# Moving five kinds of work to other slots of an attention turn, in three attention layers

## What was changed

Only the tables change. In the causal layers b and c, ScalarE copies the stacked q out of PSUM in slot 12 and the turned norm in slot 13, where it was the other way round. In layer a TensorE stacks q in slot 12 (was 14) and projects the output in slot 14 (was 15), with their copy and their sum. In layer c VectorE takes the statistics of the output in slot 6 (was 9), GpSimd makes the scale from them in slot 7 (was 11), and its sum for the residual goes from slot 7 to 11.

```diff
-    "copy_x": 4, ..., "copy_k": 10, "copy_norm": 12, "copy_q": 13, "in_norm": 11, "norm_out": 13,
-    "shift": None, "shift_now": 14, "split_lo": 7, "divide": 8, "in_stats": 5, "add_out": 15, "out_stats": 9,
-    "in_rstd": 7, "in_scale": 13, "out_rstd": 11, "add_bias": 11}
+    "copy_x": 4, ..., "copy_k": 10, "copy_norm": 13, "copy_q": 12, "in_norm": 11, "norm_out": 13,
+    "shift": None, "shift_now": 14, "split_lo": 7, "divide": 8, "in_stats": 5, "add_out": 15, "out_stats": 6,
+    "in_rstd": 7, "in_scale": 13, "out_rstd": 7, "add_bias": 11}
 SLOTS_FULL = {**SLOTS, ...
-              "stack_k": 8, "copy_k": 8, "turn_norm": 11, "copy_norm": 11, "stack_q": 14, "copy_q": 14, "project_out": 15, "add_out": 15,
+              "stack_k": 8, "copy_k": 8, "turn_norm": 11, "copy_norm": 11, "stack_q": 12, "copy_q": 12, "project_out": 14, "add_out": 14,
               "out_stats": 9, "out_rstd": 10, "norm_out": 12, "add_bias": 2}
-POOL_C = {"more": 1, "gather": (3, 5, 9, 15), "residual": 7, "rstd": 14}
+POOL_C = {"more": 1, "gather": (3, 5, 9, 15), "residual": 11, "rstd": 14}
```

More of the change, by code:

```diff
@@ L286 @@
     "project_out": 15,
-    "copy_x": 4, "copy_v": 5, "copy_out": 5, "copy_hi": 6, "copy_k": 10, "copy_norm": 12, "copy_q": 13, "in_norm": 11, "norm_out": 13,
-    "shift": None, "shift_now": 14, "split_lo": 7, "divide": 8, "in_stats": 5, "add_out": 15, "out_stats": 9,
-    "in_rstd": 7, "in_scale": 13, "out_rstd": 11, "add_bias": 11}
+    "copy_x": 4, "copy_v": 5, "copy_out": 5, "copy_hi": 6, "copy_k": 10, "copy_norm": 13, "copy_q": 12, "in_norm": 11, "norm_out": 13,
+    "shift": None, "shift_now": 14, "split_lo": 7, "divide": 8, "in_stats": 5, "add_out": 15, "out_stats": 6,
+    "in_rstd": 7, "in_scale": 13, "out_rstd": 7, "add_bias": 11}
 SLOTS_FULL = {**SLOTS, "max": tuple(range(16)), "weigh": (9, 13, 2, 5), "turn_max": 1, "turn_max_now": None, "shift": 1, "shift_now": None,
               "turn_x": 1, "copy_x": 1, "project_qk": 4, "copy_hi": 4, "split_lo": 5, "turn_out": 6, "divide": 6, "project_v": 7, "copy_v": 7,
-              "stack_k": 8, "copy_k": 8, "turn_norm": 11, "copy_norm": 11, "stack_q": 14, "copy_q": 14, "project_out": 15, "add_out": 15,
+              "stack_k": 8, "copy_k": 8, "turn_norm": 11, "copy_norm": 11, "stack_q": 12, "copy_q": 12, "project_out": 14, "add_out": 14,
               "out_stats": 9, "out_rstd": 10, "norm_out": 12, "add_bias": 2}
 ROUTE = {"stats": 13, "rstd": 14, "norm": 15, "turn": 1, "logits": 3, "rank": 3, "place": 10, "index": 11, "send": (15, 3, 5, 9)}
-POOL_C = {"more": 1, "gather": (3, 5, 9, 15), "residual": 7, "rstd": 14}
+POOL_C = {"more": 1, "gather": (3, 5, 9, 15), "residual": 11, "rstd": 14}
 def stack_rows(hd):
```

## The program it belongs to

```python
x = layernorm(x + attn_a(x))            # layer a: 16 heads of 4, no mask, uses the left 64 columns
# block 0's second half: layer b, then 8 experts, top 2
h = x + attn_b(layernorm(x, w1, b1))    # layer b: 16 heads of 8, causal
x = layernorm(x + h + moe(layernorm(h, w2, b2)))
x = layernorm(x + attn_c(x))            # layer c: 16 heads of 8, causal, biases
x = layernorm(x + routed_experts(x))    # 16 experts, top 4, and a shared one
# every attention: softmax(q k' / scale) v, then a projection by Wo and a bias
```

## The kernel as it stood

| what | value |
|---|---|
| time, median of 3 runs | 1548.14 us (1547.28 to 1550.44) |
| the profiled execution's own time, and its span | 1544.62 us, 1542.9 us |
| busy in the span | PE 86%, VectorE (DVE) 71%, PE weight loads 64%, ScalarE (ACT) 57%, GpSimd (POOL) 40% |
| 60 to 300 us, layer a | PE busy 232.00 us of 240.00, DVE 191.43, ACT 175.97, PE clock 1.00 |
| 360 to 540 us, layer b | PE busy 171.43 us of 180.00, DVE 138.98, ACT 125.50, PE clock 1.00 |
| 810 to 1080 us, layer c and the end of the stage before it | PE busy 218.60 us of 270.00, DVE 178.50, ACT 152.71, PE clock 0.91 |

### Its profile

How to read it: one execution, slowest core, us unless ns; L and a number is a source line. 1 busy time by engine, 2 the same in 40 slices (tenths; PEclk the granted TensorE clock), 3 DMA queues, 4 the chain that set the end, 5 groups by cost and what they waited for, 6 DMA issues and landing times. The chain is left out here.

```text
span 1542.9 us, 31014 instructions
## 1 busy us (share of the span) xinstructions
PE 1331.5 (86%) x9379; PEld 980.2 (64%) x9441; DVE 1092.6 (71%) x2509; ACT 873.9 (57%) x1702; POOL 609.9 (40%) x1169
## 2 busy tenths in 40 slices
PE   4899999989999999449999279999999379999997
PEld 2677777667777777336776157777777256666664
DVE  2788878756787777449999167777775177777775
ACT  1577777766776666337777046666666333333331
POOL 5011111235677777734433637777764200000000
PEclk9999999999999999769999589999999689999999
DMA  6343332122222221134443322222210300001000
GB/s 208 92 132 96 99 103 71 42 49 49 56 63 62 61 57 48 38 101 129 151 140 110 102 65 59 64 63 63 62 43 22 124 24 1 21 28 34 16 14 14
DMA packets 113935, 107.12 MB, mean 69 GB/s; under 512 B 21328, under 2 KB 93712, under 8 KB 113552
## 3 DMA queue, kind: packets, MB, share of 16 engines
q1 hardware_dynamic: 105600, 89.89, 21.1%
q0 software_dynamic: 4672, 11.54, 2.4%
q10 hardware_dynamic: 3536, 4.15, 0.8%
HBM read 47.20 MB, written 37.36 MB: 55 GB/s over the span
## 5 line engine op out<-in xcount | busy, mean ns | idle before, releaser
L988 DVE TENSOR_REDUCE ab_neg_max<-ab_ps_max 128x2 f32<-128x512 f32 (+1 forms) x448 | 298.0, 686 | 102.4 <-PE ab_ps_max L679 63.4
L858 ACT ACTIVATE ab_probs<-ab_ps_exp 128x512 f32<-128x512 f32 (+1 forms) x512 | 270.9, 543 | 133.0 <-PE ab_ps_exp L661 67.9
L679 PE MATMUL ab_ps_max<-k_blocks,ab_q_stack 128*128 128x512 f32 x448 | 216.5, 486 | 26.7 <-DMA k_blocks<-ab_k_stack 15.5
L661 PE MATMUL ab_ps_exp<-ab_q_shift,k_blocks 128*128 128x256 f32 x768 | 202.5, 321 | 0.4 <-ACT ab_probs L858 0.4
L1563 ACT ACTIVATE e_hidden<-e_ps_h 128x512 f32<-128x512 f32 (+1 forms) x104 | 62.1, 597 | 180.6 <-PE e_ps_h L1449 158.1
L988 DVE TENSOR_REDUCE c_neg_max<-c_ps_max 128x2 f32<-128x512 f32 (+1 forms) x192 | 128.7, 685 | 49.9 <-remote 23.6
L661 PEld LDWEIGHTS ab_ps_exp<-ab_q_shift,k_blocks 128*128 128x128 f32 x768 | 144.9, 192 | 12.3 <-ACT ab_probs L858 1.4
L858 ACT ACTIVATE c_probs<-c_ps_exp 128x384 f32<-128x384 f32 x256 | 121.7, 490 | 54.0 <-PE c_ps_exp L659 50.7
L679 PEld LDWEIGHTS ab_ps_max<-k_blocks,ab_q_stack 128*128 128x128 f32 x448 | 86.4, 194 | 69.5 <-DVE ab_neg_max L988 45.8
L1426 POOL TENSOR_TENSOR e_rstd<-e_var_eps,e_neg_half 128x4 f32<-128x4 f32 x8 | 8.1, 1010 | 307.2 <-DVE e_var_eps L1642 307.2
L1477 PE MATMUL e_ps_y<-e_scaled,e_w_out 128*128 128x512 f32 (+1 forms) x208 | 107.4, 599 | 10.4 <-DVE e_scaled L1774 10.4
(11 more groups left out here) (339 smaller groups left out, 3515.8 us busy)
## 6 DMA issues: line engine op xcount, KB each, us to landing
routing_slots_x<-ab_zeros SPq DMA_DIRECT2D x64, 284.0 KB, 3.2
e_w_raw<-in_r_weights SPq DMA_DIRECT2D x23, 514.5 KB, 4.2
k_blocks<-ab_k_stack SPq DMA_DIRECT2D x64, 128.0 KB, 2.6
k_blocks<-c_k_stack SPq DMA_DIRECT2D x64, 128.0 KB, 2.5
e_x_in<-routing_slots_x SPq DMA_DIRECT2D x23, 256.0 KB, 2.6
routing_slots_y<-e_y_rows SPq DMA_DIRECT2D x23, 256.0 KB, 2.0
k_blocks<-ab_k_stack SPq DMA_DIRECT2D x128, 32.0 KB, 2.0
after_stage<-ab_y_out SPq DMA_DIRECT2D x32, 128.0 KB, 2.1
```

The lines of the kernel that those rows point to most:

```text
L661: ins = pe.matmul(bank[:, kt * S:kt * S + S], keys, m.q_shift[:, b.r, G, :], start=(kt == 0), stop=True, skip_group_check=True)
L679: ins = pe.matmul(bank, queries, blocks, start=True, stop=not causal, skip_group_check=True)
L858: act.activation(m.probs[:, h, 0:b.layer.EW], ps_exp[:, h % 2, 0:b.layer.EW], ACT.Exp, scale=SCALE).then_inc(exp_done, 1)
L988: dve.tensor_reduce(m.neg_max[:, qt, GH * G + heads.start:GH * G + heads.stop], ps_max[:, n % 2, :].rearrange("p (h k) -> p h k", h=nh), A ...
```

## Measured

New time over old: 0.9961, so close to no change.

The changed kernel takes 1542.73 us (median of 8 runs, 1539.47 to 1545.59) against 1548.12 us before (8 runs, 1546.59 to 1550.68): a ratio of 0.9961, with a 95% interval of 0.9947 to 0.9975. It is faster, by 5.4 us in the medians, whose own quotient is 0.9965. One launch of the kernel before, in the last series of runs, took 7037.32 us; it is in no ratio. The profiled execution has a span of 1541.5 us, only 1.4 us under the one of before; that one was a quick one (1544.62 us of its own, under all eight times).

The account below looks back on a forecast made before the run. PE was taken to bound the kernel where the change acts: 1548 - 8 (copy waits) - 1 (layer c's statistics) = 1539 us, layer a 0; likeliest 1540.5 us, since waits seldom return in full, range 1532 to 1548 us.

Parts of the forecast that it names:

- The main cause: Layers b and c: copying q before slot 13's exponential removes PE's waits for it, 0.5 us each.
- The exponential that it pushes back is not missed: Layers b and c, slot 13: the exponential is wanted only behind the eight transposes, which take 1.06 us.
- 8 us back, half of 16 us of waits: Layers b and c: up to 16 us of PE's waits for the copy of q can go; 8 us counted.
- the two reasons given for the half: Layers b and c: the maxima's rows will end part of the waits instead; PE's later waits grow when it comes sooner.
- 1 us for taking the output statistics of layer c sooner: Layer c, statistics from slot 9 to 6: 1 us back from about 7 us of PE's waits for the maxima.
- 0 us for layer a: Layer a: PE's work is the same with little idle time, so its new order counts 0.
- The feared loss: Layer c: slot 6 statistics delay low parts, division and stacking of k, 0.7 us in 16 turns; 1552 us; slower 0.13.

## Afterwards

### Why the prediction was right in its sum and wrong in one step

The forecast was 1540.5 us (1532 to 1548) and faster; 1542.73 us was measured.

- **The main cause, right.** The forecast said that in the two causal layers TensorE waits for ScalarE's copy of the stacked q before it turns the maxima, and that copying q ahead of one exponential removes this wait. With nothing but the two copies swapped the kernel took 1542.24 us, 0.9957 of before, against 0.9961 for the whole change. The swap is the main cause of the gain. In that kernel layer c's wait for the copy fell from 5.7 us in 15 turns to 1.2 us in one, and three of its turns took 55.94 us instead of 57.09 us, 0.38 us less each.
- **"The exponential that it pushes back is not missed", wrong in layer b.** The forecast looked only at when TensorE wants the PSUM bank of that exponential back, behind the eight transposes. GpSimd's causal mask waits for the same exponential, and in GpSimd's queue the scale of the routing norm stands behind the mask. The exponential came 0.81 us later and so did everything behind it, down to TensorE's turning of the normed rows. At that turning TensorE waited 6.0 us in ten turns, where it had waited 3.7 us in eleven for q. Ten turns of layer b went from 194.16 to 196.70 us. This is shown by a kernel with the whole change in which GpSimd did 0.72 us of other work in the gap before that mask instead of between mask and scale: both waits were gone, the ten turns took 192.16 us, and the kernel 1538.52 us, 0.9924 of before. With the scale put ahead of the mask instead, GpSimd stood for VectorE's statistics, TensorE then waited 4.9 us for masks, and nothing was gained (0.9962).
- **8 us back, half of 16 us of waits: too much, and wrong in its parts.** With the two copies swapped alone the medians differ by 6.0 us, of which the turns show 4.0 us. The forecast took an even wait of 0.5 us a turn in both layers and 8 us for layer c. Layer c had 5.7 us, 1.2 us of it in a single turn, where it stayed. In layer b three early turns had 4.2 us and eleven later ones 3.7 us. What came back with the change was as uneven: three of layer b's first turns, before anything is routed, gained 3.5 us (63.56 to 60.05 us), ten behind them lost 2.5 us, and 15 turns of layer c gained 3.0 us (270.81 to 267.86 us), 3.9 us in all. That the forecast came within 2.2 us is in part luck: it discounted the waits by half for other reasons, and layer b's loss, which it did not foresee, took a part of that half; without this loss, in the kernel with the 0.72 us of work moved, the medians differ by 11.65 us. Of the two reasons given for the half, one did not come: the maxima's rows ended a wait of 0.2 us in one turn of layer c. The other did: TensorE came sooner to its next need and waited 2.1 us in two turns of layer c for the blocks of k (0.2 us before). With layer b's swap taken out and all else of the change kept, the kernel took 0.9968 of before, which cannot be told from the change: in layer b the swap's gain and loss roughly cancel.
- **1 us for taking the output statistics of layer c sooner, right in size and in another place.** It was to come out of TensorE's waits for the maxima. Moved alone the statistics left those waits as they were (8.3 us against 7.8 us) and layer c's turns too (57.05 against 57.09 us for three). What they shortened is the end of the layer, from its last turn to the next stage: 12.53 us instead of 13.64 us, and 12.48 us with the whole change. There VectorE waited, before the change, for ScalarE's norm of the last output but one; its scale now comes sooner, and VectorE waits for TensorE only. That kernel took 0.9979 of before, with an interval of 0.9965 to 0.9993. With the 3.9 us of the turns that makes 5.1 us of the 5.4 us between the medians.
- **0 us for layer a, right.** Its new order alone gave 1.0004 of before (0.9986 to 1.0022).
- **The feared loss**, statistics that hold up the stacking of k in layer c, came, with the statistics moved alone, as 1.2 us of waits for the copy of the stacked k against 0.5 us before, and cost the turns nothing.

The Trainium skill, "TensorE: Matmul & The Clock Gate", section "Architectural detail: the array is 16× 32×32, not 1× 128×128", calls the queues of ScalarE and VectorE strict FIFOs, and GpSimd's a strict FIFO within each of its cores. The traces agree: in one turn of layer b, a delay of 0.81 us at the exponential on ScalarE arrives at the mask and at the scale behind it in GpSimd's queue as 0.83 us each, and at the rows, ScalarE again, as 0.84 us.

### What to carry to other kernels

When an instruction is put ahead of another on an in-order engine, list everybody who waits for the one pushed back, and then what stands behind those waiters in their own queues: here the exponential had a second reader on GpSimd, and the price was paid by TensorE, behind GpSimd and ScalarE, at the start of the next turn. A wait that disappears is not yet a gain: measure the length of a turn with one instruction that comes once in each, stage by stage, since a change can win in one layer and lose in another; and measure what lies between the last turn and the next stage, where the earlier statistics gave their 1.1 us. When the price is a late queue on a third engine, look for the gap where that engine waits and move ready work into it; here one slot for 0.72 us of work gave 4.5 us in ten turns.

### What the runs showed of the hardware that was not expected

In single profiles TensorE's granted clock fell to half, the level of 1.2 GHz, for 3.4 us in the middle of a layer, and not in the same places from one profile to the next. In the profile of the change with layer b's old order it fell at 177.8 us, right behind a wait of TensorE of 1.4 us for the blocks of k. A wait as long (1.44 us, in layer c of the change's own profile, ending at 1081.21 us) was followed by no fall, with a clock of 1.00 from 1079.7 to 1084 us; so the wait alone does not decide it. The view of windows there (us; busy time of PE, PEld, DVE, ACT and POOL; clock; DMA share; GB/s):

```profile
170.00:177.80 7.80, 6.39 (x52) 4.56 (x45) 5.44 (x14) 5.17 (x11) 1.30 (x4) 1.00 0.24 54
177.80:181.20 3.40, 3.40 (x19) 2.90 (x19) 2.43 (x4) 1.47 (x3) 0.00 (x0) 0.51 0.91 322
181.20:190.00 8.80, 8.80 (x83) 6.27 (x83) 6.83 (x16) 6.48 (x13) 0.73 (x1) 1.00 0.14 41
```

The turn around it took 19.48 us; the same turn took 17.46 us in the kernel before. Of these 2.0 us, 0.5 us is the longer wait (1.41 against 0.95 us), and about 1.6 us is left for the fall. A fall from 323.0 to 326.5 us, in the profile with the statistics of layer c moved alone, made its turn 23.23 us long, where the three other kernels with layer b's old order had 21.63 to 21.67 us: 1.6 us again. That is almost a third of what this change is worth, so two single profiles can't be compared by their spans: in the attention stages the change's own profile had five of these short falls and the one of before had one. Turns of undisturbed stretches agreed from run to run within 0.1 us (two turns of layer b: 41.90 to 41.93 us in four kernels with the old copies, 39.64 to 39.66 us in four with the new), where the medians of before ran from 1548.12 to 1550.17 us.
